# Tower attention with compact keys, scores over one head's 32 rows, and two streams merged on a new table of times

## The chip, the cores and the metric

One core of a Trainium2 chip runs the whole kernel. The metric is device time in microseconds (us) of one execution, the median of several; lower is better.

## The reference, cut to what matters

64 images go through a vision tower (patch convolution, 4 layers of attention and MLP, width 128, 8 heads of 16), and then through a retention layer, a mixture of 8 experts, a linear attention and a second mixture of 8 experts. The change is in the attention of the tower and in the order of everything.

```python
for i in range(4):
    y = layernorm(h, ln1_w[i], ln1_b[i])
    q, k, v = (y @ qkv_w[i] + qkv_b[i]) split in 8 heads of 16
    attn = softmax(einsum('bhnd,bhmd->bhnm', q, k) * 16 ** -0.5)
    h = h + (attn @ v) @ proj_w[i] + proj_b[i]
    h = h + gelu(layernorm(h, ln2_w[i], ln2_b[i]) @ fc1_w[i] + fc1_b[i]) @ fc2_w[i] + fc2_b[i]
h = layernorm(h, norm_w, norm_b)          # then a class token, 198 tokens an image
h = h + retention(layernorm(h)); h = h + moe0(layernorm(h))
h = h + linear_attention(layernorm(h)); h = h + moe1(layernorm(h))
```

## The kernel before

Activations lie transposed, 128 features on the partitions and 2 images x 198 tokens = 396 columns beside each other. Two **streams**, A and B, each with its own buffers and four PSUM banks (`psA`, `psB`), take two images each. A **round** is both streams once through the network; `ROUNDS = 2` rounds make one iteration of a hardware loop of 8 iterations. Between iterations stand two block ends, at which all engines meet and the semaphores are cleared.

The order of the work is written out by a planner before the program is built. `stream()` lists one stream's operations with their engine (`pe` is TensorE, `act` ScalarE, `dve` VectorE), a time for each (constants such as `WIDE_A = 0.47`, `LOW = 0.09`), and what each follows. `merged()` takes the two lists and picks again and again the operation that can start first by these times, with `HANDOVER` between engines; among operations of one engine that start nearly together (`YIELD`) the one with the longest way to go wins, with `FAVOUR` and `AHEAD` added. Each engine then runs its part of that fixed `ORDER`, and waits in it on semaphores. An engine can't pass over a waiting operation to the other stream's.

Attention of one layer, in one stream:

- `qk` (L743): 4 matmuls of 128x396, for q and k of heads 0 to 3 and of heads 4 to 7. A head has 32 rows: 16 of its features and the same 16 once more.
- `q_read` (L986) puts q into SBUF; `q_split` (L1125, L1127) makes `q_parts`, rounded high part and low part.
- `k_read` (L996): 8 ScalarE reads, one for each head, each of that head's 32 partitions out of the bank of k into `k_high[:, head]`, a 128-partition tile that is zero outside these rows. `k_low` (L1136): 8 VectorE operations of 16 partitions make the low part in the same way.
- `smax` (L767) and `max` (L1144), 8 times: 4 matmuls of scores for one head and both images over all 128 rows, and a VectorE reduction for the row maximum; `max_parts`, `max_rows`, `q_shift` (L1160) bring the maximum into the rows of q.
- `st` (L791, L793) and `exp` (L1013), 16 times: 4 matmuls (high and low, two halves of the keys) into bank 0 or 1 in turn, and the exponential. `st` number k waits for `exp` number k-2.
- `av` (L805), `o_read`, `headsum` (L814), `rsum`, `o_scale`, `proj` (L820).

The matrices of k are float32r: one pass for a matmul. Others are float32 and show as two passes, each with its own weight load. At the start of each round GpSimd zeroes the key tiles of both streams (L1296, L1297) and sets ones in them (L1302).

The convolution is L726; the layernorm statistics L735 (a matmul with a constant), L971, L980, L982; the experts L915 (up), L1066, L938 (down), L1243, L1248. L943 is the turn of the output, L887 the scores of the linear attention (its operands lie on one head's 32 rows already), L739 a centring matmul of 128x396.

Of the kernel before, what the change touches and what calls it, by code (L numbers as in the profile page):

```python
# [29 lines left out]
ROUNDS = 2  # L30
# [9 lines left out]
RING = 6  # L40
LH = 4
# [15 lines left out]
def constants():  # L57
# [25 lines left out]
    c["halves"] = np.stack([-low, 1 - low], 1)  # L83
# [11 lines left out]
LONG, SHORT, LOW = 0.67, 0.34, 0.09  # L95
WIDE_A, READ_A, WIDE_V = 0.47, 0.38, 0.48
SLIM_A, SLIM_V = 0.26, 0.28

def normalized_by_image(add, after):  # L100

    sq = [add("act", "square", b, SLIM_A, after[b]) for b in range(NB)]
    st = [add("pe", "stat", b, SHORT, sq[b]) for b in range(NB)]
    r = [add("act", "rstd", b, 0.66, st[b]) for b in range(NB)]
    return [add("dve", "scale", b, SLIM_V, r[b]) for b in range(NB)]

def normalized(add, after, square=True):

    if square:  # L110
        after = add("act", "square", 0, WIDE_A, after)
    return add("dve", "scale", 0, WIDE_V, add("act", "rstd", 0, 0.99, add("pe", "stat", 0, LONG, after)))

def centered(add, after):

    after = add("act", "center_read", 0, 0.76, add("pe", "center", 0, LONG, after))
    return normalized(add, after, square=False)

def conv_ops(add, last, n):
    return [add("dve", "conv_h", b, 0.4, add("pe", "conv", b, 2.7, last)) for b in range(NB)]

def qkv_ops(add, last, n):
    prod = [add("pe", "qk", k, LONG, *last) for k in range(4)]
# [9 lines left out]
    for h in range(HEADS):  # L136
        free = [v] if h == 0 else [low[-1]] if h == 1 else [mx[h - 4 // NB]]
        p = add("pe", "smax", h, 0.36, k[h], qb[h // 4], *free)
        mx.append(add("dve", "max", h, 0.88, p))
    mt = add("dve", "max_parts", 0, 0.31, mx[-1])  # L140
    rows = add("pe", "max_rows", 0, 0.35, mt)
    return [add("dve", "q_shift", g, 0.54, rows) for g in range(2)][1]

def attn_ops(add, last, n):
    e, av, dn, on = [], [], [], []

    def o_read(i):
        dn.append(add("act", "o_read", i, 0.21, av[i]))

    def headsum(i):
        dn[i] = add("pe", "headsum", i, SHORT, dn[i])

    def o_scale(i):
        on.append(add("dve", "o_scale", i, SLIM_V, add("act", "rsum", i, 0.57, dn[i])))

    beside = {7: (o_read, 0), 9: (headsum, 0), 10: (o_scale, 0), 11: (o_read, 1), 12: (headsum, 1),
              13: (o_scale, 1), 15: (o_read, 2)}
    for k in range(HEADS * NB):  # L160
        st = add("pe", "st", k, 4 * LOW, last, *e[k - 2:k - 1] if k >= 2 else [])
        e.append(add("act", "exp", k, READ_A, st, *([av[(k - RING) // 4]] if k >= RING else [])))
        if k >= 5 and k % 4 == 1:
            av.append(add("pe", "av", (k - 5) // 4, 0.82, e[k - 2], *on[:1] if k == 13 else []))
        if k in beside:
            beside[k][0](beside[k][1])
    headsum(2)
    av.append(add("pe", "av", 3, 0.82, e[-1], on[1]))
    o_scale(2)
    o_read(3)  # L170
    p = [add("pe", "proj", i, SHORT, on[i], e[-2]) for i in range(2)]
    headsum(3)
    o_scale(3)
    p += [add("pe", "proj", i, SHORT, on[i]) for i in (2, 3)]
    return [add("dve", "proj_add", b, 0.3, p[2 + b]) for b in range(NB)]

def mlp_ops(add, last, n):
    up = [add("pe", "fc1", i, SHORT, last[i // 2]) for i in range(2 * NB)]
    g = [add("act", "gelu", b, 0.62, up[2 * b + 1]) for b in range(NB)]  # L180
    dn = [add("pe", "fc2", i, SHORT, g[i // 2]) for i in range(2 * NB)]
    return [add("dve", "fc2_add", b, 0.3, dn[2 * b + 1]) for b in range(NB)]

def retention_ops(add, last, n):
    p = [add("pe", "qk", k, LONG, last) for k in range(2)]
    q = [add("act", "q_read", k, WIDE_A, p[k]) for k in range(2)]
    v = add("act", "v_read", 0, 0.48, add("pe", "v", 0, 0.87, last))
    qb = [add("dve", "q_round", k, 0.27, q[k]) for k in range(2)]
    m = [add("dve", "max", b, 0.45, add("pe", "smax", b, 4 * LOW, qb[1])) for b in range(NB)]  # L190
    mt = add("dve", "max_parts", 0, 0.2, m[-1])
    e = [add("act", "exp", b, 0.6, add("pe", "st", b, 2 * SHORT + 8 * 0.06, mt, v)) for b in range(NB)]
    av = add("pe", "av", 0, 4 * SHORT, e[-1])
    sm = add("pe", "probsum", 0, 4 * SHORT, e[-1])
    r = add("act", "rsum", 0, 0.9, sm)
    return add("dve", "o_scale", 0, 1.0, r, av)

def linear_ops(add, last, n):
    p = [add("pe", "qk", k, LONG, last) for k in range(2)]  # L200
    vp = add("pe", "v", 0, 0.87, last)
    s0 = add("act", "qk_square", 0, WIDE_A, p[0])
    v = add("act", "v_read", 0, 0.48, vp)
    n0 = add("pe", "norm", 0, LONG, s0)
    s1 = add("act", "qk_square", 1, WIDE_A, n0)
    f0 = add("dve", "floor", 0, WIDE_V, n0)
    n1 = add("pe", "norm", 1, LONG, s1, f0)
    f1 = add("dve", "floor", 1, WIDE_V, n1)
    r0 = add("act", "rnorm", 0, 1.08, f0)
    r1 = add("act", "rnorm", 1, 1.08, f1)  # L210
    q = add("dve", "q_scale", 0, WIDE_V, r0)
    k = add("dve", "k_scale", 0, WIDE_V, r1)
    d, av = [], []
    for i in range(LH * NB // 2):
        st = add("pe", "st", i, 4 * SHORT, k, *([v] if i == 1 else [d[0]] if i == 2 else [d[2]] if i == 3 else []))
        d.append(add("dve", "decay", i, 1.1, st))
        if i >= 2:
            av.append(add("pe", "av", i - 2, 0.82, d[2 * i - 3], v))
    o = add("act", "o_read", 0, READ_A, av[-1])
    return add("dve", "proj_add", 0, WIDE_V, add("pe", "proj", 0, LONG, o))  # L220

def moe_ops(add, last, n):
    ft = F0 if n == 0 else F1
    up_name = "hid_tanh" if n == 0 else "hid_relu"
    gate = add("pe", "gate", 0, 0.59, last)
    gap = add("dve", "top", 0, 1.04, gate)
    eg = add("act", "gap_exp", 0, 0.12, gap)
    parts = add("dve", "gates", 0, 2.46, eg)
# [5 lines left out]
    def fill_down(m):  # L235
        e = m // ft
        down.append(add("pe", "down", m, LONG, hid[m], *([term[e - 2]] if e >= 2 else [])))
        if m % ft == ft - 1:
            t = add("dve", "term", e, 0.55, down[-1], cb[e])
            term.append(t if e == 0 else add("dve", "acc", e, WIDE_V, t))  # L240

    cb = []
    for e in range(E):
        for f in range(ft):
            m = e * ft + f
            u = add("pe", "up", m, LONG, last, *bank_free())
            hid.append(add("act", up_name, m, WIDE_A, u, *([down[m - 4]] if m >= 4 else [])))
# [3 lines left out]
            if m == 1:  # L251
                ct = add("act", "ct_read", 0, READ_A, add("pe", "gateT", 0, 0.17, parts))
        c = add("pe", "spread", e, 0.18, ct, *bank_free())
        cb.append(add("act", "spread_read", e, READ_A, c, *([term[e - 2]] if e >= 2 else [])))
# [6 lines left out]
def signals(kind, n):  # L261
# [5 lines left out]
        "conv": {"conv_psum": NB, "h": NB + 1, "zeroed": 6},  # L267
# [3 lines left out]
        "qkv": {"qk_psum": 4, "q": 2, "q_high": 2, "q_parts": 2, "k": HEADS, "k_low": HEADS, "v_psum": 1, "v": 1,  # L271
                "smax_psum": HEADS, "max": HEADS, "mt_hi": 1, "mt": 1, "mrow_psum": 2, "q_aug": 2},
# [18 lines left out]
def stream():  # L291
# [4 lines left out]
    def step(kind, n, rnd, build):  # L296
# [3 lines left out]
        def add(engine, name, i, us, *follows):  # L300
            ops.append((engine, name, i, us, [f for f in follows if f is not None], kind, n, rnd, begins))
# [6 lines left out]
    for rnd in range(ROUNDS):  # L308
        step("conv", 0, rnd, lambda add: conv_ops(add, last, 0))
        for l in range(DEPTH):  # L310
# [6 lines left out]
        step("tower_out", 0, rnd, lambda add: add("dve", "tower_out", 0, 0.6, *last))  # L317
# [6 lines left out]
            "dve", "out_add", 0, WIDE_V, add("act", "affine", 0, WIDE_A, normalized(add, add("dve", "sum_z", 0, WIDE_V, last)))))  # L324
# [5 lines left out]
            "act", "out_read", 0, 0.6, add("pe", "out_turn", 0, 0.43, add("dve", "out_add", 0, WIDE_V, last))))  # L330
# [7 lines left out]
HANDOVER = {("pe", "act"): 0.2, ("pe", "dve"): 0.2, ("act", "pe"): 0.28, ("dve", "pe"): 0.28, ("act", "dve"): 0.15,  # L338
            ("dve", "act"): 0.15, ("dve", "dve"): 0.13, ("act", "act"): 0.05, ("pe", "pe"): 0.0}

YIELD = 0.08
AHEAD = 16.0
FAVOUR = {"conv": -187, "ln_h": 99, "qkv": 207, "attn": -518, "mlp": -37, "ln_full": 45, "retention": 113, "ln_z": -5,
# [1045 lines left out]
```

## Time and profile before

| | us |
|---|---|
| three runs, median (lowest to highest) | 8234.31 (8233.64 to 8241.72) |
| the profiled execution, its own time | 8228.7 |
| its span, first to last instruction | 8227.0 |
| TensorE busy | 7087.5 (86%) |
| ScalarE busy | 5332.9 (65%) |
| VectorE busy | 3991.0 (49%) |
| mean granted TensorE clock, share of full | 0.938 |

### The profile page before, as it was taken

How to read it: one execution, taken by the hardware profiler on the slowest of the kernel's cores; microseconds unless marked ns; L12 is line 12 of the kernel's file. 1: busy time of each engine (PE TensorE's matmuls, PEld its weight loads, DVE VectorE, ACT ScalarE, POOL GpSimd, SP SyncE). 2: the span in 40 equal slices, each digit the busy share in tenths (PEclk: the TensorE clock that was granted, in tenths of full speed). 3: DMA queues.
4: the chain of work that ended last, by engine and by line, in shares of the span. 5: the costliest groups of instructions: out<-in, count | busy, mean ns of one | idle time of the engine just before them, and what ended most of it. 6: DMA issues, size and time to landing. Idle time of an engine off the chain costs nothing. (4 is left out here: it accounts for less than half of the span.)

```text
span 8227.0 us, 118712 instructions
## 1 busy us (share of the span) xinstructions
PE 7087.5 (86%) x42852; PEld 4972.1 (60%) x42852; DVE 3991.0 (49%) x8532; ACT 5332.9 (65%) x11248; POOL 279.9 (3%) x204
## 2 busy tenths in 40 slices
PE   4898888989889898898988989889898898978889
PEld 3656656566565665656556565665656656566565
DVE  3535446363453635536355463544535446354553
ACT  1766747667576675757757576575765757657576
POOL 1000000000000000000000000000000000000000
PEclk9999989999899998999989999899998999989999
DMA  3010020100202002020020201102010020200202
GB/s 82 1 20 7 1 26 1 23 3 1 26 1 24 2 1 26 1 25 1 1 26 1 25 1 11 15 1 25 1 21 6 1 25 1 24 2 1 25 1 25
DMA packets 115863, 105.66 MB, mean 13 GB/s; under 512 B 8020, under 2 KB 113760, under 8 KB 114624
## 3 DMA queue, kind: packets, MB, share of 16 engines
q1 hardware_dynamic: 102240, 91.19, 8.8%
q8 instruction: 375, 6.14, 0.3%
q10 hardware_dynamic: 13024, 6.49, 0.3%
q14 instruction: 224, 1.84, 0.1%
HBM read 91.17 MB, written 6.49 MB: 12 GB/s over the span
## 5 line engine op out<-in xcount | busy, mean ns | idle before, releaser
L791 PE MATMUL psB<-q_partsB,keysB 128*99 128x198 f32 x2048 | 529.5, 299 | 224.9 <-ACT workB L1013 192.4
L1013 ACT ACTIVATE workA<-psA 99x396 f32<-99x396 f32 x1024 | 483.6, 499 | 359.1 <-PE psA L793 354.7
L791 PE MATMUL psA<-q_partsA,keysA 128*99 128x198 f32 x2048 | 535.1, 302 | 199.4 <-ACT workA L1013 176.2
L1066 ACT ACTIVATE workB<-psB,vec 128x396 f32<-128x396 f32 x768 | 452.0, 591 | 379.1 <-PE psB L915 372.7
L938 PE MATMUL psA<-workA,w 128*128 128x396 f32 x1536 | 645.2, 506 | 0.0
L938 PE MATMUL psB<-workB,w 128*128 128x396 f32 x1536 | 635.0, 499 | 0.0
L1066 ACT ACTIVATE workA<-psA,vec 128x396 f32<-128x396 f32 x768 | 440.2, 590 | 296.2 <-PE psA L915 293.9
L1013 ACT ACTIVATE workB<-psB 99x396 f32<-99x396 f32 x1024 | 483.3, 501 | 136.7 <-PE psB L793 132.0
L791 PEld LDWEIGHTS psA<-q_partsA,keysA 128*99 128x99 f32 x2048 | 388.1, 190 | 280.8 <-issue 239.7
L791 PEld LDWEIGHTS psB<-q_partsB,keysB 128*99 128x99 f32 x2048 | 351.1, 171 | 314.4 <-issue 253.9
L1144 DVE TENSOR_REDUCE negmB<-psB 99x4 f32<-99x788 f32 x512 | 485.9, 974 | 81.3 <-PE psB L767 77.8
L1144 DVE TENSOR_REDUCE negmA<-psA 99x4 f32<-99x788 f32 x512 | 479.2, 973 | 80.4 <-PE psA L767 78.2
L793 PE MATMUL psA<-q_partsA,keysA 128*99 128x198 f32 x2048 | 490.9, 281 | 0.0
L915 PE MATMUL psB<-workB,w 128*128 128x396 f32 x1024 | 427.7, 502 | 34.4 <-ACT workB L1066 34.4
L793 PE MATMUL psB<-q_partsB,keysB 128*99 128x198 f32 x2048 | 455.6, 263 | 0.0
L915 PE MATMUL psA<-workA,w 128*128 128x396 f32 x1024 | 449.5, 525 | 1.0
L1243 DVE SCALAR_TENSOR_TENSOR workA<-psA,vec,qA 128x396 f32<-128x396 f32 x224 | 140.9, 629 | 613.6 <-PE psA L938 613.6
L938 PEld LDWEIGHTS psA<-workA,w 128*128 128x128 f32 x1536 | 295.8, 195 | 214.1 <-issue 33.8
L938 PEld LDWEIGHTS psB<-workB,w 128*128 128x128 f32 x1536 | 293.7, 192 | 213.3 <-issue 9.4
L767 PE MATMUL psA<-keysA,q_partsA 128*99 128x198 f32 x2048 | 331.1, 296 | 77.7 <-ACT vaA L1001 49.6
L793 PEld LDWEIGHTS psA<-q_partsA,keysA 128*99 128x99 f32 x2048 | 393.1, 192 | 0.7
L1243 DVE SCALAR_TENSOR_TENSOR workB<-psB,vec,qB 128x396 f32<-128x396 f32 x224 | 141.0, 629 | 485.8 <-PE psB L938 484.7
(374 smaller groups left out, 15636.6 us busy)
## 6 DMA issues: line engine op xcount, KB each, us to landing
arenaA<-in_x SPq DMA_DIRECT2D x204, 189.0 KB, 10.0
arenaB<-in_x SPq DMA_DIRECT2D x204, 189.0 KB, 9.6
w<-in_m_w SPq DMA_DIRECT2D x2, 2048.0 KB
out<-workA ACTq DMA_DIRECT2D x16, 198.0 KB
out<-workB ACTq DMA_DIRECT2D x16, 198.0 KB
w<-in_m_w SPq DMA_DIRECT2D x2, 1024.0 KB
wqk<-in_w_qk SPq DMA_DIRECT2D x1, 1024.0 KB
fc<-in_w_fc SPq DMA_DIRECT2D x2, 512.0 KB
```

The source lines that it names most:

```text
L767: mm = pe.matmul(G.ps[0:TT, (i * NB + b) % 4, qt * TOK:(qt + 1) * TOK], G.q_parts[:, i // 4, b * TOK + qt * TT:b * TOK + (qt + 1) * TT], G ...
L791: pe.matmul(o, G.k_high[:, 4 * grp + j, keys_of], G.q_parts[:, grp, b * TOK:(b + 1) * TOK], start=True, stop=False)
L793: mm = pe.matmul(o, G.k_low[:, 4 * grp + j, keys_of], G.q_parts[:, 2 + grp, b * TOK:(b + 1) * TOK], start=False, stop=True)
L915: pe.matmul(bank(G, r % 2), w1[n][:, i, :], src[:, :], start=True, stop=True)\
L938: pe.matmul(bank(G, 2 + e % 2), w2[n][:, i, :], G.hid[:, i % 4, :], start=(f == 0), stop=(f == ft - 1)).then_inc(S["down"], 1)
L1013: act.activation(G.ring[0:TT, i % RING, :], G.ps[0:TT, i % 2, 0:2 * TOK], ACT.Exp, scale=HD ** -0.5).then_inc(S["exp"], 1)
L1066: act.activation(G.hid[:, i % 4, :], bank(G, r % 2), ACT.Gelu_apprx_tanh if n == 0 else ACT.Relu, bias=v("m0_b1" if n == 0 else "m1_b1", i ...
L1144: dve.tensor_reduce(G.negm[:, i], src, X, ALU.max, negate=True).then_inc(S["max"], 1)
L1243: dve.scalar_tensor_tensor(out=G.acc if i == 0 else G.sq, in0=bank(G, 2 + i % 2), scalar=v("m0_b2" if n == 0 else "m1_b2", i), in1=G.cb[:, ...
```

## The change

Keys are compact: one tile for four heads, 128 partitions used. ScalarE reads k in 2 operations instead of 8 and VectorE makes the low part in 2 instead of 8; a new GpSimd operation (`k_fix`) stands between them. q goes from PSUM through a masked ScalarE read (`q_mask`) and one VectorE operation (`q_both`) in place of a read, a cast and a difference. The scores use only the 32 rows of their head: `smax` takes two heads of one image, in two banks, `st` one head as before. GpSimd's zeroing shrinks to the pad columns. `PAIRS` is 8. The planner gets for each operation a latency, a step (until its engine is free) and a favour of its own, smaller handovers, GpSimd as a fourth engine and a table load that may lie ahead of the wait. `ROUNDS` is 4, so the loop has 4 iterations.

```diff
-ROUNDS = 2
+ROUNDS = 4
 ITERS = BATCH // (NB * NG * ROUNDS)
...
-LONG, SHORT, LOW = 0.67, 0.34, 0.09
-WIDE_A, READ_A, WIDE_V = 0.47, 0.38, 0.48
+TIMES = {
+    "attn": {"av": (0.88, 0.81, -4684.3), "exp": (0.494, 0.381, -1110.3), "headsum": (0.501, 0.3, -3599),
+        ... "st": (0.539, 0.422, -5745.9)},
+    "conv": {"conv": (5.494, 5.315, 357.2), ...},
+    "qkv": {"k_fix": (0.675, 0.656, -2624.8), "k_low": (0.626, 0.536, -7025.7), "k_read": (0.588, 0.486, -1086.8),
+        ... "q_both": (0.629, 0.569, 1211.6), "q_mask": (0.68, 0.565, -3639.7), "smax": (0.423, 0.219, 2833.6), ...},
...
 def conv_ops(add, last, n):
-    return [add("dve", "conv_h", b, 0.4, add("pe", "conv", b, 2.7, last)) for b in range(NB)]
+    c = [add("pe", "conv", b, last) for b in range(NB)]
+    add("pool", "zero", 0, c[-1])
+    return [add("dve", "conv_h", b, c[b]) for b in range(NB)]
...
 def qkv_ops(add, last, n):
...
-    q = [add("act", "q_read", k, WIDE_A, prod[k]) for k in range(2)]
-    vp = add("pe", "v", 0, 0.87, q[0])
-    k = [add("act", "k_read", h, WIDE_A, prod[2]) for h in range(4)]
-    v = add("act", "v_read", 0, 0.48, vp)
-    k += [add("act", "k_read", h, WIDE_A, prod[3]) for h in range(4, HEADS)]
-    qb = [add("dve", "q_split", i, 0.95, q[i]) for i in range(2)]
-    low = [add("dve", "k_low", h, 0.54, k[h]) for h in range(HEADS)]
+    m = [add("act", "q_mask", k, prod[k]) for k in range(2)]
+    both = [add("dve", "q_both", k, m[k]) for k in range(2)]
+    vp = add("pe", "v", 0, both[0])
+    k = [add("act", "k_read", g, prod[2 + g]) for g in range(2)]
+    v = add("act", "v_read", 0, vp)
+    fix = [add("pool", "k_fix", g, k[g]) for g in range(2)]
+    low = [add("dve", "k_low", g, fix[g]) for g in range(2)]
...
-HANDOVER = {("pe", "act"): 0.2, ("pe", "dve"): 0.2, ("act", "pe"): 0.28, ("dve", "pe"): 0.28, ...}
-YIELD = 0.08
-AHEAD = 16.0
-LOAD_COUNTS = 0.0
-TABLE_LOAD = 1.4
+HANDOVER = {... ("act", "pe"): 0.1, ("dve", "pe"): 0.1, ("pe", "act"): 0.038, ("pe", "dve"): 0.039, ...}
+YIELD = 0.017
+AHEAD = -52.5
+LOAD_COUNTS = 0.085
+TABLE_LOAD = 1.28
...
 smax:
-                            for b in range(NB):
-                                for qt in range(2):
-                                    mm = pe.matmul(G.ps[0:TT, (i * NB + b) % 4, qt * TOK:(qt + 1) * TOK],
-                                                   G.q_parts[:, i // 4, b * TOK + qt * TT:b * TOK + (qt + 1) * TT],
-                                                   G.k_high[:, i, b * TOK:(b + 1) * TOK], start=True, stop=True)
+                            for qt in range(2):
+                                for j in (first, first + 1):
+                                    r = slice(32 * j, 32 * j + 32)
+                                    mm = pe.matmul(G.ps[0:TT, j, qt * TOK:(qt + 1) * TOK],
+                                                   G.q_parts[r, grp, b * TOK + qt * TT:b * TOK + (qt + 1) * TT],
+                                                   G.k_high[r, grp, b * TOK:(b + 1) * TOK], start=True, stop=True)
 st:
-                                pe.matmul(o, G.k_high[:, 4 * grp + j, keys_of],
-                                          G.q_parts[:, grp, b * TOK:(b + 1) * TOK], start=True, stop=False)
+                                pe.matmul(o, G.k_high[r, grp, keys_of],
+                                          G.q_parts[r, grp, b * TOK:(b + 1) * TOK], start=True, stop=False)
...
 gpsimd:
-                            pool.memset(high, 0.0).then_inc(G.s["zeroed"], 1)
-                            pool.memset(low, 0.0).then_inc(G.s["zeroed"], 1)
...
-                                pool.memset(low[32 * j:32 * j + 32, :, j, :, 1:TOK], 1.0).then_inc(G.s["zeroed"], 1)
+                        elif op == "k_fix":
+                            pool.wait_ge(S["k"], at["k"] + i + 1)
+                            pool.tensor_scalar(real(G.ring[:, 3 + i, :]), real(G.k_high[:, i, :]).bitcast(F32),
+                                               halves[:, 2:3], qk_alt[:, n, 1, i:i + 1], ALU.mult, ALU.add)\
+                                .then_inc(S["k_fix"], 1)
```

## Rows read from the trace of the kernel before

**Rows 1.** The page: busy time, share of the span and instructions of each engine.

```profile
PE 7087.5 (86%) x42852; PEld 4972.1 (60%) x42852; DVE 3991.0 (49%) x8532; ACT 5332.9 (65%) x11248; POOL 279.9 (3%) x204
```

**Rows 2.** Windows: round 1, round 2, tower, other stages, one layer of both streams.

```profile
core 0: us, PE busy (x) PEld busy (x) DVE busy (x) ACT busy (x) POOL busy (x), PEclk, DMA share, GB/s
1155.30:1655.40 500.10, 437.10 (x2653) 305.95 (x2654) 247.48 (x524) 331.53 (x699) 17.07 (x12) 0.94 0.09 11
1655.40:2165.50 510.10, 443.42 (x2685) 309.55 (x2683) 248.26 (x537) 334.65 (x706) 17.29 (x12) 0.94 0.09 11
1185.00:1442.00 257.00, 213.50 (x1753) 168.98 (x1755) 158.45 (x282) 185.06 (x433) 1.82 (x3) 0.93 0.00 1
1442.00:1655.40 213.40, 196.39 (x819) 115.24 (x812) 78.93 (x232) 136.52 (x246) 0.00 (x0) 0.97 0.20 23
7799.70:7864.50 64.80, 55.08 (x444) 44.65 (x443) 39.98 (x72) 48.43 (x114) 0.00 (x0) 0.92 0.01 1
```

**Rows 3.** Groups by line, whole run: busy us, mean ns, idle before and its end.

```profile
L791 PE MATMUL psA<-q_partsA,keysA 128*99 128x198 f32 x2048 | 535.1, 302 | 199.4 <-ACT workA L1013 176.2 <-DVE q_partsA L1160 20.6
L1066 ACT ACTIVATE workB<-psB,vec 128x396 f32<-128x396 f32 x768 | 452.0, 591 | 379.1 <-PE psB L915 372.7 <-PE psB L938 0.9
L1136 DVE SCALAR_TENSOR_TENSOR keysA<-psA,vec,keysA 16x394 fp32r<-16x394 f32 x512 | 319.4, 624 | 17.3 <-POOL keysA L1302 3.1
L996 ACT ACTIVATE keysA<-psA,vec 32x394 fp32r<-32x394 f32 x512 | 297.3, 581 | 19.5 <-ACT workB L1084 4.2
L1127 DVE SCALAR_TENSOR_TENSOR q_partsA<-q_partsA,halves,qA 128x396 fp32r<-128x396 f32 x128 | 80.7, 630 | 4.5
```

**Rows 4.** Timeline of one layer: start, duration, instructions; idle and its end in brackets.

```profile
7803.81 0.25 PE L791 MATMUL psB<-q_partsB,keysB 128*99 128x198 f32 x1
7803.90 0.26 PE L793 MATMUL psB<-q_partsB,keysB 128*99 128x198 f32 x1
7804.08 0.88 PE L805 MATMUL psB<-workB,vaB 99*32 99x198 f32 x16
7804.73 2.40 ACT L996 ACTIVATE keysA<-psA,vec 32x394 fp32r<-32x394 f32 x4
7807.15 0.89 ACT L1013 ACTIVATE workB<-psB 99x396 f32<-99x396 f32 x2
7807.80 0.46 PE L791 MATMUL psB<-q_partsB,keysB 128*99 128x198 f32 x1 [2.29 <-ACT workB L1013]
7808.05 0.37 PE L793 MATMUL psB<-q_partsB,keysB 128*99 128x198 f32 x1
7838.76 0.46 PE L791 MATMUL psA<-q_partsA,keysA 128*99 128x198 f32 x1 [2.00 <-ACT workA L1013]
```

**Rows 5.** Timeline of TensorE: experts, then scores on 32 rows (L887).

```profile
3007.51 0.83 PE L915 MATMUL psA<-workA,w 128*128 128x396 f32 x2
3008.18 0.83 PE L938 MATMUL psA<-workA,w 128*128 128x396 f32 x2
...
3095.66 0.50 PE L743 MATMUL psB<-zB,wlin 128*128 128x396 f32 x1
3096.09 0.92 PE L887 MATMUL psA<-qA,arenaA 32*99 32x198 f32 x8
3096.93 1.12 PE L752 MATMUL psB<-wvb,zB 128*99 128x128 f32 x8
```

**Rows 6.** Timeline at the end of an iteration.

```profile
2156.04 0.68 PE L943 MATMUL psB<-ident,hB 128*99 128x128 f32 x4 [1.93 <-DVE hB L1280]
2165.48 11.02 PE L726 MATMUL psA<-arenaA,cw 96*128 96x196 f32 x32 [8.77 <-issue]
```

**Rows 7.** By line: duration ns min/median/max, first and last start.

```profile
L1125 DVE CAST q_partsA<-qA x128: 357/364/4440, 164.9 to 7930.7; 128x396 fp32r<-128x396 f32 x128
L1296 POOL MEMSET keysA<- x16: 2738/2743/2744, 151.0 to 7731.8; 128x3168 f32 x16
L1302 POOL MEMSET keysA<- x64: 744/749/967, 156.5 to 7740.0; 32x788 f32 x64
```

More of the change, by code:

```diff
@@ L100, in normalized_by_image @@
 def normalized_by_image(add, after):
[L102 to L105, printed above, removed]
+    sq = [add("act", "square", b, after[b]) for b in range(NB)]
+    st = [add("pe", "stat", b, sq[b]) for b in range(NB)]
+    r = [add("act", "rstd", b, st[b]) for b in range(NB)]
+    return [add("dve", "scale", b, r[b]) for b in range(NB)]
@@ L140, in qkv_ops @@
-    mt = add("dve", "max_parts", 0, 0.31, mx[-1])
-    rows = add("pe", "max_rows", 0, 0.35, mt)
-    return [add("dve", "q_shift", g, 0.54, rows) for g in range(2)][1]
+    prod = [add("pe", "qk", k, *last) for k in range(4)]
+    m = [add("act", "q_mask", k, prod[k]) for k in range(2)]
[4 more added lines that the diff above has]
+    fix = [add("pool", "k_fix", g, k[g]) for g in range(2)]
@@ L145, in attn_ops @@
+    low = [add("dve", "k_low", g, fix[g]) for g in range(2)]
+    mx = []
+    for i in range(PAIRS):
+        free = [v, both[1]] if i == 0 else [k[1], low[1]] if i == 1 else [mx[i - 2]]
+        p = add("pe", "smax", i, k[i // 4], both[i // 4], *free)
+        mx.append(add("dve", "max", i, p))
+    mt = add("dve", "max_parts", 0, mx[-1])
+    rows = add("pe", "max_rows", 0, mt)
+    return [add("dve", "q_shift", g, rows) for g in range(2)][1]
 def attn_ops(add, last, n):
@@ L178, in mlp_ops @@
+    return [add("dve", "proj_add", b, p[2 + b]) for b in range(NB)]
 def mlp_ops(add, last, n):
[L179 to L182, printed above, removed]
+    up = [add("pe", "fc1", i, last[i // 2]) for i in range(2 * NB)]
+    g = [add("act", "gelu", b, up[2 * b + 1]) for b in range(NB)]
@@ L185, in retention_ops @@
+    dn = [add("pe", "fc2", i, g[i // 2]) for i in range(2 * NB)]
+    return [add("dve", "fc2_add", b, dn[2 * b + 1]) for b in range(NB)]
 def retention_ops(add, last, n):
[L186 to L196, printed above, removed]
-def linear_ops(add, last, n):
[L200 to L212, printed above, removed]
+    p = [add("pe", "qk", k, last) for k in range(2)]
@@ new lines, in retention_ops @@
+    q = [add("act", "q_read", k, p[k]) for k in range(2)]
+    v = add("act", "v_read", 0, add("pe", "v", 0, last))
+    qb = [add("dve", "q_round", k, q[k]) for k in range(2)]
+    m = [add("dve", "max", b, add("pe", "smax", b, qb[1])) for b in range(NB)]
+    mt = add("dve", "max_parts", 0, m[-1])
+    e = [add("act", "exp", b, add("pe", "st", b, mt, v)) for b in range(NB)]
+    av = add("pe", "av", 0, e[-1])
+    sm = add("pe", "probsum", 0, e[-1])
+    r = add("act", "rsum", 0, sm)
+    return add("dve", "o_scale", 0, r, av)
@@ new lines, in linear_ops @@
+def linear_ops(add, last, n):
+    p = [add("pe", "qk", k, last) for k in range(2)]
+    vp = add("pe", "v", 0, last)
+    s0 = add("act", "qk_square", 0, p[0])
+    v = add("act", "v_read", 0, vp)
+    n0 = add("pe", "norm", 0, s0)
+    s1 = add("act", "qk_square", 1, n0)
+    f0 = add("dve", "floor", 0, n0)
+    n1 = add("pe", "norm", 1, s1, f0)
+    f1 = add("dve", "floor", 1, n1)
+    r0 = add("act", "rnorm", 0, f0)
+    r1 = add("act", "rnorm", 1, f1)
+    q = add("dve", "q_scale", 0, r0)
+    k = add("dve", "k_scale", 0, r1)
@@ L236, in fill_down @@
         e = m // ft
-        down.append(add("pe", "down", m, LONG, hid[m], *([term[e - 2]] if e >= 2 else [])))
+        down.append(add("pe", "down", m, hid[m], *([term[e - 2]] if e >= 2 else [])))
         if m % ft == ft - 1:
-            t = add("dve", "term", e, 0.55, down[-1], cb[e])
-            term.append(t if e == 0 else add("dve", "acc", e, WIDE_V, t))
+            t = add("dve", "term", e, down[-1], cb[e])
+            term.append(t if e == 0 else add("dve", "acc", e, t))
     cb = []
@@ L245, in moe_ops @@
             m = e * ft + f
[L246 to L247 removed]
+            u = add("pe", "up", m, last, *bank_free())
+            hid.append(add("act", up_name, m, u, *([down[m - 4]] if m >= 4 else [])))
             ring.append(hid[-1])
@@ L251, in moe_ops @@
             if m == 1:
-                ct = add("act", "ct_read", 0, READ_A, add("pe", "gateT", 0, 0.17, parts))
-        c = add("pe", "spread", e, 0.18, ct, *bank_free())
-        cb.append(add("act", "spread_read", e, READ_A, c, *([term[e - 2]] if e >= 2 else [])))
+                ct = add("act", "ct_read", 0, add("pe", "gateT", 0, parts))
+        c = add("pe", "spread", e, ct, *bank_free())
+        cb.append(add("act", "spread_read", e, c, *([term[e - 2]] if e >= 2 else [])))
         ring.append(cb[-1])
@@ L298, in step, with add @@
         begins = dict(at)
-        def add(engine, name, i, us, *follows):
-            ops.append((engine, name, i, us, [f for f in follows if f is not None], kind, n, rnd, begins))
+        def add(engine, name, i, *follows):
+            ops.append((engine, name, i, TIMES[kind][name], [f for f in follows if f is not None], kind, n, rnd, begins))
             return len(ops) - 1
@@ L365, in merged @@
             for e, q in queues[g].items():
-                if not q or any(f not in end[g] for f in ops[q[0]][4]):
+                if not q or any(f not in done[g] for f in ops[q[0]][4]):
                     continue
-                _, name, _, us, follows, kind, *_ = ops[q[0]]
-                ready = max([end[g][f] + HANDOVER[ops[f][0], e] for f in follows], default=0.0)
-                need = TABLES.get(name)
-                load = TABLE_LOAD if e == "act" and need and need != table else 0.0
-                start = max(free[e], ready)
-                weight = path[q[0]] + FAVOUR.get(kind, 0) + (AHEAD if g == 0 else 0.0)
-                heads.append((start + LOAD_COUNTS * load, g, e, weight, start + load, us, need))
-        first = best = min(heads, key=lambda head: head[:3])
+                i = q[0]
+                _, name, _, (latency, step, favour), follows, *_ = ops[i]
+                ready = max([done[g][f] + HANDOVER[ops[f][0], e] for f in follows], default=0.0)
+                need = TABLES.get(name) if e == "act" else None
+                load = TABLE_LOAD if need and need != table else 0.0
+                heads.append((max(free[e], ready) + LOAD_COUNTS * load, e, path[i] + favour + (AHEAD if g == 0 else 0.0),
+                              max(free[e] + load, ready), latency, step, need, g))
+        first = best = min(heads, key=lambda head: head[0])
         for other in heads:
-            if other[2] == first[2] and other[0] < first[0] + YIELD * first[5] + 1e-9 and other[3] > best[3]:
+            if other[1] == first[1] and other[0] < first[0] + YIELD * first[5] + 1e-9 and other[2] > best[2]:
                 best = other
-        _, g, e, _, start, us, need = best
-        if e == "pe" and start - free[e] > 1.5:
-            us *= 1.5
+        _, e, _, start, latency, step, need, g = best
         i = queues[g][e].pop(0)
-        free[e] = end[g][i] = start + us
-        if e == "act" and need:
-            table = need
+        done[g][i] = start + latency
+        free[e] = start + step
+        table = need or table
         order.append((g, ops[i]))
@@ L450, in tower_kernel @@
             G.arena = nc.alloc_sbuf_tensor_at(f"arena{t}", [D, 2 * KW], F32, offset=place)
-            G.k_high, G.k_low = (G.keys[:, i * KW:(i + 1) * KW].rearrange("p (h n) -> p h n", h=HEADS) for i in range(2))
+            G.k_high, G.k_low = (G.keys[:, 2 * i * NC:2 * (i + 1) * NC].rearrange("p (g n) -> p g n", g=2) for i in range(2))
             assert NB * GRID * XW <= 2 * KW
```

241 lines of the change are left out of this document (140 added, 101 removed).

## The prediction

> **What bounds the kernel now.** I read the page first: TensorE is busy for 86% of the span, ScalarE 65%, VectorE 49% [rows 1]. So no engine is full, and TensorE is the nearest to it. The windows come second, because they part the stages. Take the second iteration, 1010.2 us for two rounds. In its first round the tower takes 257.0 us and the other stages (with the way to the next round) 213.4; TensorE is idle for 43.5 us of the tower and for 17.0 of the rest [rows 2]. A layer of the tower, both streams, takes 64.8 us: TensorE busy 55.1, ScalarE 48.4, VectorE 40.0, granted clock 0.92 [rows 2]. A clock of 0.92 over two levels of 1.00 and 0.50 is 16% of the time at 1.2 GHz, 10.4 us of the 64.8; what TensorE does in that time would take half as long at 2.4 GHz, so up to 5.2 us go there. With the idle 9.7 (64.8 - 55.1) that is **14.9 us of a layer that better order and earlier operands can at most give back**. In the other stages the clock is 0.97, so 6% of the 213.4 us, 12.8, are at the low level and cost up to 6.4; with the idle 17.0 that is 23.4 us of a round.
>
> The timeline says whom TensorE waits for in a layer. At 7804.73 ScalarE is in a run of four key reads of stream A (2.40 us), the second such run of the layer; the exponential of stream B stands behind it and starts at 7807.15, and `st` of B starts at 7807.80 after an idle of 2.29 us. The same happens with the streams changed over, idle 2.00 before 7838.76 [rows 4]. These two are 4.3 of the 9.7 idle us. Behind the first the clock has gone: a score matmul of 198 columns lasts 0.26 before and 0.37 after [rows 4]. In the whole run the matmuls of L791 in stream A alone waited 199.4 us, 176.2 of them for `exp` [rows 3].
>
> **The change, part by part.**
>
> *Keys and queries.* There are 4 layers x 16 rounds = 64 layers of both streams. ScalarE's key reads: 8 of 0.581 in one stream become 2. A read of 32 partitions takes 0.581 and one of 128 x 396 with a bias takes 0.591 [rows 3], so time goes with the columns: 4.65 becomes 1.18, 6.9 us less ScalarE in a layer of both streams, 48.4 to 41.5. `k_low` on VectorE: 8 of 0.624 become 2, 4.99 to 1.25; `q_split`, 0.364 at the median and 0.630 [rows 3, 7], becomes one operation of the 0.63 kind. In both streams that is 2 x 3.74 + 4 x 0.364 = 8.9 us less VectorE in a layer, 40.0 to 31.1. New on GpSimd: `k_fix`, a scaling of 394 columns. No row shows one. GpSimd fills 3168 columns in 2.743 and 788 in 0.749 [rows 7], which makes 0.84 ns a column and 0.09 fixed, so 0.42 as the lower bound; twice that, 0.84, for reading and computing as well; I take 0.6, between them, as it is a plain streaming operation like the fill. It lies on the way of the keys, which was 4.65 + 0.62 = 5.3 us and becomes 1.18 + 0.6 + 0.62 = 2.4 (2.2 to 2.7): shorter by about 2.9 in each stream. GpSimd has nothing else to do, so behind a waiting `k_fix` stands at most the other stream's. VectorE's `k_low` waits one engine longer than before, and behind it stand the other stream's maxima, up to 0.6 us late twice in a layer and stream; the 31.1 of 64.8 us busy cover that, and if they don't it is 4 x 0.6 = 2.4 us of a layer, which is taken from the 8.0 below in the second rival.
>
> *Scores on 32 rows.* Today's step from one score matmul to the next is 0.09, from 7803.81 to 7803.90 [rows 4]. L887 shows what 32 rows do: 8 passes of 198 columns in 0.84 us, from 3096.09 to 3096.93 [rows 5]. Two passes of 396 columns take 0.67, from 3007.51 to 3008.18 [rows 5], so 8 passes of half the columns, one after the other, would take 1.33. Two heads, in two banks, run at once. So `smax`, now 4 x 0.09 = 0.36, falls to 0.18; `st` has one head in one bank, nothing to run beside it within the operation, and stays at 0.36. 64 `smax` in a round x 0.18 = 11.5 us less TensorE.
>
> *Changes of shape.* The 32-row matmuls cost something when they stand between 128-row ones. The pass before L887 takes 0.43 (3095.66 to 3096.09) where such a pass takes 0.33, and L887's 0.84 is more than the 0.67 of two heads side by side, the change at its end among it [rows 5]. Before `av` the same, 0.18 in place of 0.09, from 7803.90 to 7804.08 [rows 4]. So 0.09 at each change. Going down TensorE's timeline of the layer of rows 2 I counted 16 changes today (both sides of 8 `av`), and 56 if `st` and `smax` count as 32-row work in the same order. 40 x 4 layers x 0.09 = 14.4 us more in a round. Bounds: none, if the new order puts scores beside scores; 22 if each of 24 x 2 operations of a layer stands alone (80 more).
> The Trainium skill says the same of the mechanism (TensorEngine Tiling (Array Packing), Key Properties: a change of tiling mode drains the array), and by it alone a kernel that alternates such matmuls with full ones pays at each turn; the trace agrees, with 0.09.
> *Both together*: -11.5 + 14.4 = +2.9 a round, **+46** in 16 rounds.
>
> *What the relief and the new table of times make of the order.* This is the largest term and can't be read off a row. The old table has the convolution at 2.7 where it takes some 5.4 (L726, 11.02 for two images [rows 6]), `k_read` at 0.47 for 0.581 [rows 3], and `exp` at 0.38 for 0.45 (0.89 for two) [rows 4]; an order made with these puts operations where their operands are late. Of the 9.7 idle us of a layer, 4.3 are behind runs of key reads that no longer exist; of the other 5.4 I give the new table about 40%, 2.1. Idle falls by 6.4, two thirds. TensorE idles less before its half-clock stretches, so I let a third of the 5.2 come back, 1.6. **-8.0 in a layer, -512** in 64. Bounds: 0 (the chain of one stream is as long as before in its other parts) and -14.9. Outside the tower nothing is computed otherwise; of the 23.4 us I take a quarter, **-6 a round, -96** in all (0 to -23.4 a round). The image loads are issued in the planner's order now; they run in the other stages, at a DMA share of 0.20 [rows 2], long before the next convolution, and cost nothing; late by a whole load they would show as an idle of L726.
>
> *Four rounds in an iteration.* An iteration ends with 8.77 us in which TensorE has nothing [rows 6], and the round with the end takes 510.1 where the one without takes 500.1 [rows 2]. Four of eight ends go: 4 x 10.0 = **-40** (-35 to -80, the latter if the drifting apart of the streams that follows also helps).
>
> *GpSimd's zeroing.* The cast of q takes 0.357 at least and 4.44 at most [rows 7]. I take the long ones for casts that meet the fills of 2.74 us at the head of an iteration, where nothing is ahead of them: about 4.1 us too long, 8 times, 33 us. Stream B's convolution hides about half, so **-16** (0 to -33).
> VectorE and GpSimd share a way into SBUF by the Trainium skill (GPSIMD Engine Reference, its table of specifications: contention with VectorE instructions in a 2-port mode or with two SBUF inputs). This row agrees. By that rule `k_fix` gives some of it back: at most 256 of them x 0.6 = 154 us of VectorE, which has a third of each layer to spare; I charge nothing.
>
> **The sum**, against the profiled execution's own 8228.7: -512 - 96 + 46 - 40 - 16 = -618, 7611. The median of the runs is 5.6 above it: **7615**, rounded.
>
> **The rivals.**
>
> - *The order uses little of the relief* (2 in 10). For it: TensorE is busy for 85% of a layer already, and its own work does not shrink. Then only about half of the idle behind key reads goes, -2.5 in a layer, nothing elsewhere: -160 + 46 - 40 - 16 = -170, 8065 as a median.
> - *The order uses nearly all of it* (11 in 100). ScalarE and VectorE would be 64% and 48% busy at the old length, so nothing but TensorE binds. -13 in a layer and -12 in the rest: -832 - 192 + 46 - 56 = -1034, 7200. Against it: two streams in a fixed order, with eight score and maximum steps in turn in each, leave gaps that no third stream fills.
> - *Slower: the clock* (7 in 100). Scores would fill a quarter of the array's rows. If TensorE were granted 1.2 GHz in them, a layer's `st` (32 of 0.36, 11.5) and `smax` (16 of 0.18, 2.9) would cost 14.4 us more: +7 in place of -8, 64 x 7 = +448, and with the other terms (-96 + 46 - 56) +342, 8575. It decides from about 10 of these 14.4 us on, where -8.0 becomes +2 and outweighs the other terms. For it: nothing excludes it, L887 is too short. Against: in the round of rows 2 the clock is better outside the tower, where L887 is, than in it.
> - *No measurable difference* (2 in 100): the chains of the streams set the layer and their waits move elsewhere. My forecast has 60 in 100, with a range of its own from 7380 to 7860.
>
> **The numbers.** A measurement tells this kernel from itself to about 0.2%, 16 us. Faster by more: 0.60 + 0.20 + 0.11, less a little for the mild end of the second case, 0.90; the same 0.02; slower 0.08. The range is 7270 to 8040: below it lies a good half of the third case, above it half of the second and the slower ones, 2 in 10 in all.
>
> **What would show it.** Right: `k_read` and `k_low` of 128x394 with a quarter of the instructions and 0.6 each; a step of `smax` near 0.05 a matmul and of `st` still 0.09; a layer near 57 us with ScalarE near 41 busy and TensorE idle near 3.5; four gaps of 9 us, not eight. Wrong: a layer above 62 us, a clock in the tower below 0.92, `st` matmuls at 0.17 throughout, or TensorE waiting for `k_low` or for the maxima where it waited for `exp`.

## The result, and the profile after

The changed kernel takes **8599.71 us** (median of 4; 8512.8 to 8614.71) against 8237.99 for the kernel before, timed beside it: ratio **1.0426**, 95% interval 1.040 to 1.0452. I had forecast 7615 with a range up to 8040, and faster with 0.90. It is slower, and lies where my third rival put it (8575, chance 0.07): TensorE's clock.

The page of the kernel after (its own time 8614.71 us, span 8612.9), with the clock in 40 slices, in tenths of 2.4 GHz:

```profile
PE 7816.0 (91%) x42852; PEld 5107.9 (59%) x42852; DVE 3392.0 (39%) x7510; ACT 5007.4 (58%) x10532; POOL 180.3 (2%) x300
...
PEclk9797887979769788797976979888797786978879
```

Against [rows 1]: VectorE is 599 us less busy, for the 570 of my count. ScalarE is 326 us less busy where I had 444: the key reads did give 444 (595 to 151), but 52 more table loads of 1.283 us take 67 of it back, and the masked read of q, 0.680 for some 0.593, another 20. TensorE is busy for 91% of the span, 5 points more, with the same 42852 instructions. It did not wait more, it ran slower: the mean clock is 0.827 where it was 0.938. The windows, the second round of the kernel after, its tower, its other stages and one layer of both streams, columns as in [rows 2]:

```profile
core 0: us, PE busy (x) PEld busy (x) DVE busy (x) ACT busy (x) POOL busy (x), PEclk, DMA share, GB/s
1164.00:1686.20 522.20, 481.39 (x2669) 311.81 (x2668) 210.09 (x466) 312.75 (x658) 10.97 (x18) 0.84 0.09 11
1185.60:1494.20 308.60, 285.04 (x1854) 193.66 (x1853) 134.94 (x241) 175.66 (x413) 9.53 (x15) 0.76 0.01 2
1494.20:1686.20 192.00, 174.76 (x750) 102.44 (x747) 67.45 (x190) 129.04 (x228) 0.00 (x0) 0.98 0.12 14
...
1300.70:1367.80 67.10, 60.97 (x449) 42.24 (x448) 31.86 (x56) 42.38 (x102) 2.68 (x4) 0.80 0.01 1
```

The tower's clock is 0.76, which is 48% of its time at 1.2 GHz where it was 14%; outside the tower the clock is 0.98. The lengths of these two windows do not compare with those of before, as they are not cut at the same work (1854 TensorE instructions for 1753 in the tower, 750 for 819 outside it); the whole round takes 522.2 us for 500.1. In the layer shown ScalarE is busy 42.4 us and VectorE 31.9, as forecast (41.5, 31.1), idle time of TensorE fell from 9.7 to 6.1, and the layer still takes 67.1 for 64.8. From the first `qk` of stream A in one layer to that in the next it is 66.6 to 72.6 us in two rounds, where the kernel before took 61.3 to 64.8.

What the two levels do to a matmul, in TensorE's timeline of the kernel after (start, duration, line; the `av` matmuls are now L857):

```profile
1312.22 1.55 PE L857 MATMUL psB<-workB,vaB 99*32 99x198 f32 x16
1313.70 0.65 PE L818 MATMUL psA<-keysA,q_partsA 32*99 32x198 f32 x4
1314.28 1.03 PE L872 MATMUL psB<-qB,wp 128*128 128x198 f32 x2
...
1320.92 0.34 PE L843 MATMUL psA<-q_partsA,keysA 32*99 32x198 f32 x2
1321.10 0.26 PE L845 MATMUL psA<-q_partsA,keysA 32*99 32x198 f32 x2
1321.19 0.26 PE L843 MATMUL psA<-q_partsA,keysA 32*99 32x198 f32 x2
1321.29 0.25 PE L845 MATMUL psA<-q_partsA,keysA 32*99 32x198 f32 x2
...
1327.29 0.30 PE L843 MATMUL psA<-q_partsA,keysA 32*99 32x198 f32 x1 [1.24 <-ACT workA L1065]
1327.43 0.25 PE L845 MATMUL psA<-q_partsA,keysA 32*99 32x198 f32 x1
1327.52 0.25 PE L843 MATMUL psA<-q_partsA,keysA 32*99 32x198 f32 x1
1327.62 0.25 PE L845 MATMUL psA<-q_partsA,keysA 32*99 32x198 f32 x1
...
1329.21 0.88 PE L857 MATMUL psA<-workA,vaA 99*32 99x198 f32 x16
```

The same 16 `av` matmuls take 1.55 at the low level and 0.88 at the full one. In the 12 us before the first three rows TensorE is idle for no longer than 0.38 at a time; the clock is low while TensorE works. The rows in the middle show something that I had not counted on: `st` of two neighbouring heads, issued together, run side by side (x2 at one start), 8 matmuls in 0.62 us from the first start to the last end, where the 4 of one head alone (from 1327.29) take 0.58.

The groups of the new operations, whole run (busy us, mean ns, idle before):

```profile
L1348 POOL TENSOR_SCALAR workA<-keysA,halves,qk_alt 128x394 f32<-128x394 f32 x128 | 86.0, 676 | 1875.2 <-ACT keysA L1048 1875.2
...
L1182 DVE SCALAR_TENSOR_TENSOR keysA<-psA,halves,workA 128x394 fp32r<-128x394 f32 x128 | 80.3, 628 | 71.1 <-POOL workA L1348 69.7
...
L1048 ACT ACTIVATE keysA<-psA,vec 128x394 fp32r<-128x394 f32 x128 | 75.3, 588 | 35.1 <-PE psA L792 32.2
```

0.588 for a key read of 128 partitions (0.581 for 32 before [rows 3]), 0.628 for `k_low`, 0.676 for `k_fix`, inside 0.42 to 0.84.

### The profile page after: what moved, and what is told of

Same layout as the page of the kernel before. It is cut to its first block and busy times, and to the rows that moved or that the text cites. A ratio compares the mean times of both kernels' runs of the same rounds, so it can differ in the third digit from the quotient of the medians.

```text
span 8612.9 us, 116122 instructions
## 1 busy us (share of the span) xinstructions
PE 7816.0 (91%) x42852; PEld 5107.9 (59%) x42852; DVE 3392.0 (39%) x7510; ACT 5007.4 (58%) x10532; POOL 180.3 (2%) x300
## 3 DMA queue, kind: packets, MB, share of 16 engines
q14 instruction: 189, 1.55, 0.1%
## 5 line engine op out<-in xcount | busy, mean ns | idle before, releaser
L990 PE MATMUL psB<-workB,w 128*128 128x396 f32 x1536 | 640.1, 500 | 0.0
L843 PE MATMUL psB<-q_partsB,keysB 32*99 32x198 f32 x2048 | 464.9, 342 | 38.7 <-ACT workB L1065 33.7
L843 PE MATMUL psA<-q_partsA,keysA 32*99 32x198 f32 x2048 | 427.4, 325 | 80.0 <-ACT workA L1065 77.7
L967 PE MATMUL psB<-workB,w 128*128 128x396 f32 x1024 | 447.3, 523 | 40.5 <-ACT workB L1118 40.5
L843 PEld LDWEIGHTS psB<-q_partsB,keysB 32*99 32x99 f32 x2048 | 315.4, 204 | 232.7 <-issue 217.7
L843 PEld LDWEIGHTS psA<-q_partsA,keysA 32*99 32x99 f32 x2048 | 292.3, 192 | 255.0 <-issue 227.7
L845 PE MATMUL psB<-q_partsB,keysB 32*99 32x198 f32 x2048 | 408.6, 299 | 0.0
L845 PE MATMUL psA<-q_partsA,keysA 32*99 32x198 f32 x2048 | 379.2, 286 | 0.0
L784 PE MATMUL psA<-workA,meanm 128*128 128x198 f32 (+1 forms) x768 | 278.9, 467 | 61.9 <-ACT workA L1023 41.3
L845 PEld LDWEIGHTS psB<-q_partsB,keysB 32*99 32x99 f32 x2048 | 327.7, 214 | 0.0
```

Of the source, the lines that this page charges most:

```text
L784: pe.matmul(o, meanm[:, :], G.sq[:, cols], start=True, stop=True)\
L843: pe.matmul(o, G.k_high[r, grp, keys_of], G.q_parts[r, grp, b * TOK:(b + 1) * TOK], start=True, stop=False)
L845: mm = pe.matmul(o, G.k_low[r, grp, keys_of], G.q_parts[r, 2 + grp, b * TOK:(b + 1) * TOK], start=False, stop=True)
L967: pe.matmul(bank(G, r % 2), w1[n][:, i, :], src[:, :], start=True, stop=True)\
L990: pe.matmul(bank(G, 2 + e % 2), w2[n][:, i, :], G.hid[:, i % 4, :], start=(f == 0), stop=(f == ft - 1)).then_inc(S["down"], 1)
```

## The experiments

Each version was timed beside the kernel before, whose median was 8220.7 to 8239.3 in the different sessions; so a difference between two versions of different sessions is known to some 20 us, and their ratios to the kernel before compare them better. "Changes" is how often TensorE goes from a matmul of one tile shape to another in a round, counted down its timeline.

| | time, us | ratio to before (95%) | clock | changes |
|---|---|---|---|---|
| before | 8238 | | 0.938 | 83 |
| the change | 8600 | 1.0426 (1.040 to 1.0452) | 0.827 | 232 |
| *order and keys of before* | | | | |
| scores on 32 rows | 9108 | 1.1068 (1.1043 to 1.1093) | 0.806 | 228 |
| scores on 64 rows | 8922 | 1.0845 (1.0827 to 1.0863) | 0.841 | 228 |
| scores on 66 rows | 8850 | 1.0748 (1.0729 to 1.0767) | 0.845 | 83 |
| only `smax` on 32 | 8869 | 1.0793 (1.0775 to 1.0811) | 0.856 | 164 |
| only `st` on 32 | 9131 | 1.1137 (1.1089 to 1.1185) | 0.836 | 235 |
| four rounds | 8249 | 1.0031 (1.0021 to 1.0041) | 0.935 | |
| new table and order, four rounds | 8191 | 0.9963 (0.9951 to 0.9976) | 0.952 | |
| *the change* | | | | |
| with scores on 128 rows | 7691 | 0.9352 (0.9336 to 0.9368) | 0.962 | 85 |
| the same, two rounds | 7785 | 0.9453 (0.9436 to 0.947) | 0.960 | |
| only `smax` on 32 | 7716 | 0.9385 (0.9369 to 0.940) | 0.965 | 173 |
| only `st` on 32 | 8146 | 0.9884 (0.9866 to 0.9902) | 0.919 | 232 |
| wide keys by GpSimd | 7777 | 0.9444 (0.9427 to 0.9461) | 0.959 | 173 |

**Scores on 32 rows, in the kernel before.**

```diff
-                                   G.k_high[:, i, b * TOK:(b + 1) * TOK], start=True, stop=True)
+                                   G.k_high[r, i, b * TOK:(b + 1) * TOK], start=True, stop=True)
 (r = the 32 rows of the head; the same for q_parts, and in st)
```

> The kernel before with one edit: st and smax of the tower use only the 32 rows of their head, keys, order and rounds as before. Theory 1 (32-row scores bring TensorE's clock down): mean clock falls from 0.94 to about 0.83, the tower's share at 1.2 GHz from 15% to about half, and with nothing else to pay for it the time rises by more than the change did, to 8800 to 9200 us. Theory 2 (the new order or the four rounds bring it down): clock stays at 0.93 to 0.94 and the time within 1.5% of 8234 us.

9108 us at 0.806. With nothing else changed the 32-row scores cost 884 us, and the order, the rounds and the new operations are not needed for it. Theory 1 holds and theory 2 falls.

**Scores on 128 rows, in the changed kernel.**

```diff
-                            r = slice(32 * j, 32 * j + 32)
+                            r = slice(0, D)
```

> The changed kernel with one edit: st and smax run over all 128 rows of the compact keys, so each score sums four heads and the output is another one; instructions, columns and order stay. Theory 1: clock back at 0.93 or more and the time at the forecast of the prediction, 7500 to 7800 us. Theory 2: clock stays near 0.83 and time near 8600 us.

7691 us at 0.962: 909 us faster than the change, and 1% above my forecast, for a kernel that differs from the change in the rows of its scores alone. The windows of one tower and one layer:

```profile
core 0: us, PE busy (x) PEld busy (x) DVE busy (x) ACT busy (x) POOL busy (x), PEclk, DMA share, GB/s
1076.00:1327.60 251.60, 231.74 (x1853) 181.00 (x1852) 134.03 (x241) 171.85 (x414) 9.46 (x15) 0.98 0.01 2
...
1177.20:1233.80 56.60, 51.30 (x451) 41.23 (x450) 31.52 (x56) 41.76 (x102) 2.67 (x4) 1.00 0.01 2
```

A layer of 56.6 us (forecast near 57), ScalarE 41.8 busy, and the clock full throughout.

**64 rows, and 66 rows.** Both fill half of the array; the 66-row version was meant to do it without the changes of shape.

```diff
+                                r0 = 32 * j // 64 * 64
+                                r = slice(r0, r0 + 64)        # 64-row version
+                                r = slice(0, 66)              # 66-row version
```

> The kernel before with st and smax on 64 rows, the half of the array in which the head lies; it changes shape as often as on 32 rows. If what counts is how much of the array the scores fill: clock between those of 32 and 128 rows, 0.87 to 0.91, time 8350 to 8700 us. If it is the changes of shape and their gaps: clock and time as in the 32-row version of the kernel before.

> The kernel before with st and smax on rows 0 to 65 whatever the head (so the scores are others than the reference's). More than 64 rows are no tile of their own, so TensorE changes shape no oftener than in the kernel before, but only half of the array is filled. Theory A (fill): clock and time near the 64-row version, 0.84 and 8922 us, less what the changes of shape cost it, so 8700 to 8900. Theory B (changes of shape): clock 0.93 and 8220 to 8300 us.

Both versions are slower than I had expected of half the array: 8922 us at 0.841 for a range of 8350 to 8700 at 0.87 or more. The end of `st` and the matmul on 128 rows behind it, in the 66-row version and then in the 64-row version, which also has two operations of `st` side by side:

```profile
1318.88 0.26 PE L795 MATMUL psB<-q_partsB,keysB 66*99 66x198 f32 x1
1318.98 0.85 PE L735 MATMUL psA<-workA,meanm 128*128 128x198 f32 x4
...
1321.83 0.35 PE L795 MATMUL psB<-q_partsB,keysB 64*99 64x198 f32 x2
...
1326.65 0.25 PE L797 MATMUL psB<-q_partsB,keysB 64*99 64x198 f32 x1
1326.84 0.94 PE L735 MATMUL psA<-workA,meanm 128*128 128x198 f32 x4
```

The step is 0.10 us in the 66-row version, that of two matmuls of one shape, and 0.19 in the 64-row version. So 66 rows bring no change of shape; that version has as few as the kernel before and still takes 8850 us at 0.845. So the changes of shape are not what brings the clock down; **how much of the array the scores fill** is. They are the smaller part of the 64-row time: 72 us lie between the two versions (80 by the ratios), for 145 changes a round, 2320 in all. That is 0.03 us a change net of what the 64-row version gains by operations side by side; the step above bears out 0.09 for one change by itself. A stretch of the 66-row version's tower, at clock 0.75:

```profile
core 0: us, PE busy (x) PEld busy (x) DVE busy (x) ACT busy (x) POOL busy (x), PEclk, DMA share, GB/s
1267.00:1521.00 254.00, 220.76 (x1515) 178.27 (x1516) 140.93 (x242) 158.36 (x369) 0.00 (x0) 0.75 0.00 1
```

**Which scores.**

```diff
 smax alone:  G.q_parts[r, ...], G.k_high[r, ...] in smax, st as before
 st alone:    G.q_parts[r, ...], G.k_high[r, ...] in st, smax as before
```

> The kernel before with smax alone on 32 rows, a third of the score matmuls (32 of 96 in a layer and stream). Theory A, the clock goes with how much of the array is in use over time: a third or less of the loss of both together (884 us), so 8350 to 8520 us. Theory B, it goes with the changes of shape: smax stands alone between other work more often than st, so more than half of the changes and of the loss, 8650 us or more.

> The kernel before with st alone on 32 rows, two thirds of the score matmuls. Theory A: two thirds or more of the 884 us, 8800 to 9050. Theory B: less than half of it, 8550 or less.

> The changed kernel with st on 128 rows (its output is then another one) and smax on 32 as in the change, two heads at a time. By theory A the clock is 0.92 to 0.95 and the time 7750 to 7950; smax alone saves TensorE what the prediction gave it, about 11 us a round, but pays in clock. By theory B clock 0.88 or less and time above 8100.

> The changed kernel with smax on 128 rows (output another one) and st on 32. With smax alone on 32 rows the new order kept its clock, 0.965, and took 7716 us. Theory A: the loss is in st, one head and two thirds of the score matmuls; clock 0.83 to 0.87, 8300 to 8600 us. Theory B: the changes of shape are fewer than in the changed kernel by a third; clock about 0.88, 8200 to 8350.

In the order of before, each alone costs nearly as much as both: 648 and 911 us against 884. A third of the matmuls does not cost a third. Theory A as I had written it, in proportion, is wrong there, and theory B, which came nearer with `smax`, fails with `st` and with the 66 rows. (`st` alone lies above theory A's range of 8800 to 9050 as well; its executions run from 9056 to 9204.) In the new order `smax` alone costs 25 us and nothing of the clock (0.965, better than either theory had), `st` alone 455, both 909. For `st` alone both theories had expected more, 8200 us at least, and it took 8146 at 0.919. The losses do not add up in either order, and neither theory gives their sizes; why stays open. The dense new order keeps its clock with quarter-filled `smax` (two heads side by side), the looser one of before doesn't (one head at a time). Which of these two differences it is, the density or the two heads, was not taken apart.

**Four rounds.**

```diff
-ROUNDS = 2
+ROUNDS = 4
```

> The kernel before with four rounds in an iteration and nothing else. My prediction's term: -40 us, 8190 to 8200. Rival: the longer order of the old table drifts and gains nothing or loses: 8234 or more.

> The changed kernel with 128-row scores (output another one) and two rounds in an iteration in place of four. My prediction's term says four more ends of an iteration cost 40 us: 7691 becomes about 7730. The old order lost 0.3% with four rounds, so the rival is that the rounds gain nothing: 7690 or less.

Under the table of before four rounds lose 0.3%; with the new order they gain 94 us (7785 to 7691; 83 by the ratios). My -40 was right for neither.

**The new table alone.** Keys, reads and 128-row scores of before; planner, `TIMES` and four rounds of the change.

```diff
+TIMES = {... "q_read": (0.591, 0.531, ...), "q_split": (1.06, 1.0, ...), "k_read": (0.581, 0.595, ...),
+         "k_low": (0.624, 0.655, ...), "smax": (0.53, 0.375, ...), "st": (0.539, 0.375, ...)}
```

> The keys, reads and 128-row scores of the kernel before, but the merging rule, table of times and four rounds of the changed one (for operations that the new table lacks, durations from the trace of before). It shares out the gain of the 128-row version of the changed kernel, 8224 to 7691 us, 533 us. If most of it is the relief of ScalarE and VectorE, as the prediction had it: 8050 to 8250 us. If most is the new order: 7750 to 7950 us.

8191 us, 0.4% faster than before. Of the 533 us that the change gains with its clock whole, 500 need what this version leaves out: the compact keys, the new way of q, `smax` by pairs and the smaller zeroing. I take the relief of ScalarE and VectorE to be most of it, with an order that uses it; these parts were not taken one by one. The favours of the table were not fitted to this list of operations, so 30 us is a lower bound for an order.

**A version that beats both.** GpSimd copies each head's rows into tiles that are zero elsewhere, and `st` reads these over 128 rows; `smax` stays on the compact keys, which lie in `G.q`'s place.

```diff
+                        elif op == "k_wide":
+                            g2, part, j = i // 8, i % 8 // 4, i % 4
+                            r = slice(32 * j, 32 * j + 32)
+                            pool.tensor_copy(real(dst[r, 4 * g2 + j, :]), real(src[r, g2, :])).then_inc(S["k_wide"], 1)
...
-                                pe.matmul(o, G.k_high[r, grp, keys_of],
-                                          G.q_parts[r, grp, b * TOK:(b + 1) * TOK], start=True, stop=False)
+                                pe.matmul(o, G.w_high[:, 4 * grp + j, keys_of],
+                                          G.q_parts[:, grp, b * TOK:(b + 1) * TOK], start=True, stop=False)
```

> A version meant to beat both kernels: compact reads of k and smax on 32 rows as in the change, but GpSimd, otherwise idle, copies each head's 32 rows of both parts of k into tiles that are zero elsewhere (16 copies in a layer and stream), and st runs over all 128 rows of them. If the clock is all that was wrong with the change: clock 0.94 to 0.96 and 7750 to 7950 us. If GpSimd's copies (16 of 0.4 to 0.7 us, 13 to 22 us of a layer of about 61) come too late for st: 8000 us or more, with st waiting for them.

7777 us, 5.6% faster than before and 9.6% than the change (7777 / 8600). The copies and a layer in its profile:

```profile
L1364 POOL CAST keysA<-k_highA 32x394 fp32r<-32x394 f32 x512 | 260.3, 508 | 32.5
```

```profile
core 0: us, PE busy (x) PEld busy (x) DVE busy (x) ACT busy (x) POOL busy (x), PEclk, DMA share, GB/s
...
1658.10:1715.40 57.30, 51.37 (x451) 38.99 (x450) 31.38 (x56) 41.76 (x102) 19.20 (x38) 1.00 0.01 2
```

32 copies of 0.508 and 4 `k_fix` keep GpSimd busy for 19.2 of a layer's 57.3 us, beside everything else. The clock is 1.00. It is 86 us behind the 128-row version (76 by the ratios); `smax` on 32 rows cost 25 where it was tried alone. The run also shows what fill means here: three quarters of the rows of `st`'s keys are zeros, and the mean clock is 0.959, against 0.965 in the version with only `smax` on 32 rows, where all 128 rows of `st` hold keys. So it is the rows that the matmuls use, and not values other than zero in them, that keep the clock up.

## Why the prediction was wrong

*The step that failed* is in "What the relief and the new table of times make of the order": "TensorE idles less before its half-clock stretches, so I let a third of the 5.2 come back". I took the clock to follow TensorE's idle time, and the term for the scores on 32 rows had nothing in it for the clock. The clock follows the fill of the array as well: the changed kernel and its 128-row version are equally busy (91% and 90%), and have 0.827 and 0.962. By the clocks they spend 2 x 0.173 x 8613 = 2980 and 2 x 0.038 x 7691 = 584 us at 1.2 GHz, 2396 more. If TensorE's work alone filled these, they would cost half, 1198; the times differ by 909.
The Trainium skill (TensorE: Matmul & The Clock Gate, Part 1) has the clock gate follow how busy TensorE has been lately. By the profile's busy share that rule would have left the clock where it was or better (86% busy before, 91% after); the measurement decides: 0.938 fell to 0.827, and matmuls of the same number and length on half of the rows did not hold the clock that those on all rows held (0.845 for 0.938).

I had the mechanism as the rival "Slower: the clock" (8575 for 8600), and gave it 7 in 100. That its price came so near is luck in part: it charged the score matmuls alone, and the rows above have `av` at the low level too, 1.55 for 0.88; and the gains that it was set against came out 131 us smaller than I had them. What I put against the rival was weak. L887, in the kernel before, comes in groups of 8 or 16 short passes between full ones, and I had called it too short myself; that the clock is good around it says nothing of a tower with 96 score matmuls on 32 rows in a layer and stream.

*Keys and queries*: right. 0.588 and 0.628 for the wide operations, 42.4 and 31.9 us busy in a layer for 41.5 and 31.1.

*The order*: with the clock whole the layer takes 56.6, 8.2 less than before; I had 8.0, and that is luck in part. TensorE's idle time fell by 4.4 (9.7 to 5.3) and not by 6.4, and its busy time by 3.8 (55.1 to 51.3), at a clock of 1.00, where I had 1.6. Other layers give less: from `qk` to `qk` of stream A it is 56.6 each time for 61.3 to 64.8, some 7 us. The share between the causes was not as I had it: the table alone gives 30 us, four rounds among them, and the compact keys with what belongs to them let the order do the rest.

*Scores on 32 rows and changes of shape*: the count was near (160 more a round forecast, 145 and 149 counted). The net of +46 us came from -184 for `smax` and +230 for the changes. Where `smax` alone is on 32 rows, with 88 more changes a round, the same prices give -184 + 127 = -57, and it measures +25. A change by itself is 0.09 as I had it; what all of them cost in a kernel no run separates from what is gained side by side. I also missed that `st` of two heads can run side by side.

*Four rounds*: -40 was mis-sized, +25 under the old table and -94 under the new. *The other stages*: no run here gives their term. Stream B now leads stream A by some 50 us, so that towers and experts overlap, and a window cut outside the tower holds 748 TensorE instructions in the 128-row version for 819 before. *GpSimd's zeroing* was not measured by itself. The sum without the scores was -664 and measured -533 (7691 for 8224), so for a kernel with full-height scores the forecast would have been 7570, 1.6% too low. By my estimate of 7 us in 64 layers the towers gave some 450 of the 533, so that the other stages, the four rounds and the zeroing together gave some 80 where I had 152.

*Left open*: how density and heads side by side share in keeping the clock with `smax`, and why `smax` adds nothing to what `st` alone costs in the order of before (9108 and 9131, closer than the executions of the second are to each other) and about doubles it in the new one.

## What to carry to other kernels

A matmul on 32 or 64 rows lasts as long as one on 128 and still isn't the same to the chip: here it cost the clock, and with it every matmul around it. Before a block-sparse operand is made compact, ask what its zeros do for the array's fill; here it paid to read and reduce the compact form and to let an idle engine (32 copies of 0.51 us a layer) write the zeros' form for TensorE. And read the granted clock by stage beside the busy share: a TensorE that is busier than before with the same instructions is slower, not better used.

## What the runs showed that I had not expected

- Half of the array is nearly as bad as a quarter: 8922 us on 64 rows and 9108 on 32, against 8224 on 128.
- Losses that do not add: 648 and 911 us apart, 884 together; in the new order 25 and 455 apart, 909 together.
- Score matmuls of two heads in different 32-row groups and banks start together, 8 in 0.62 us, also across two operations.
- A GpSimd copy of 32 x 394 takes 0.508 us, a scaling of 128 x 394 takes 0.676.
